# Attention maxima subtracted by a row of ones in the masked keys, with the query copies moved to ScalarE

## The chip, the cores and the metric

The kernel is one program on one core of a Trainium2 chip. A core has TensorE (PE), VectorE (DVE), ScalarE (ACT), GpSimd (POOL) and SyncE (SP), each with its own queue of instructions, and they wait for one another by semaphores. The metric is the device time of one execution in microseconds (us), lower is better.

## The reference

16 batches of 128 tokens with 256 features go through cross-attention with 16 heads of 16 features over 128 context tokens, and then through a layer of 8 experts of which each token uses its best two.

```python
x = x + xattn(layernorm(x), ctx, ctx, wq, bq, wk, bk, wv, bv)   # 16 heads, softmax over keys
x = x + ffn(layernorm(x), Wg, bg, W1, b1, W2, b2)

def xattn(q, k, v, ...):
    scores = einsum('bhqd,bhkd->bhqk', qh, kh) * scale
    return einsum('bhqk,bhkd->bhqd', softmax(scores), vh)

def ffn(x, ...):
    scores, idx = top_k(softmax(x @ Wg + bg), 2)
    scores = scores / (sum(scores) + 1e-8)
    # combine_w: the two scores, spread over 8 experts
    for e in range(8):
        output += (gelu(x @ W1[e] + b1[e]) @ W2[e] + b2[e]) * combine_w[..., e:e+1]
```

## The kernel before

The program has an attention stage over the 16 batches, a short stage in which the token lists of the experts are finished, and an expert stage that gathers rows by these lists. The change touches the first alone, and its start.

Batches run in groups of U = 4: `body(q, last)` is written out for the first and last group, and a hardware loop covers the two between. Inside a group, position u = 0 to 3 is batch b = 4q + u. Each engine has its own `body`, and the order of its instructions is written out by hand. All waits are semaphores.

Heads are packed. Four row groups of 32 partitions on TensorE hold two heads each per chunk c of 128 features; `mask_keys` (ScalarE, line 685) stores the keys twice, once for each head of a pair, with the other head's rows made zero. `scores` (line 432) makes the scores with queries on the partitions, and `row_max` (VectorE, line 866) takes the negated maxima over keys: four reductions of 128x512, one for each row group, into `negmax`. The softmax itself needs the scores with keys on the partitions, so `turn_max` (line 454) transposes the maxima, ScalarE copies them to `negmaxT` (line 691), and `scores_turned` forms the scores again in turned form (line 441) and adds the maxima by a second set of matmuls, with `pick_row` as weights that pick one row for each head (line 447). ScalarE's `exp_probs` (line 713) then takes the exponential, `times_v` (line 461) multiplies by the values with a column of ones for the sum, ScalarE copies the result (line 738), and `turn_o` (line 475) transposes it back.

For a body of batch b, TensorE's order is: turned scores of b, scores of b+1, transposed input of b+2 (402), values of b+1 (414), keys of b+2 (408), times_v of b, queries of b+2 (423), transposed maxima of b+1 (454), transposed second layernorm of b-1 (469), `turn_o` of b (475), at positions 0 and 2 a piece of routing (391, or 380 to 384), router logits of b-1 (481).

VectorE's order is: row maxima of b+1 (866), copy of the queries of b+2 with their bias (`copy_q`, 856), then `residual(b)`: reciprocals of the sums (903), scaled output `att` (905), residual x1 (910), statistics of the second layernorm (913, 915, 917), reading of the logits of b-1 (929), at position 0 the adding of token ids (1076) and at position 2 the products for the ranks (1017), then the wait for GpSimd's power (1324) and the normalised rows (925). Last comes the routing work of the group before, of another size at each position: at u = 3 and in part at u = 2 the one-hot rows `hot_s` and `hot_c` (1065, 1066). In the first group ScalarE and GpSimd also prepare the first expert's weights behind their part of each batch.

The router's logits of all batches stand in one PSUM bank, so TensorE's next scores wait for `logits_read`, and at u = 1 for `ids_added`, at u = 3 for the reading of the ranks.

## Time and profile before

| | |
|---|---|
| median of 3 runs | 444.47 us (444.13 to 450.53) |
| profiled execution, and its span from first to last instruction | 444.12 us, 442.4 us |
| mean granted TensorE clock, as a share of full speed | 0.948 |
| 0 to 25 us (start): busy PE, DVE, ACT | 17.28, 13.14, 10.97 us |
| 25 to 180 us (attention): busy PE, DVE, ACT | 136.84, 111.40, 87.74 us |
| 180 to 200 us (lists): busy PE, DVE, ACT | 7.76, 9.93, 2.57 us |
| 200 to 442 us (experts): busy PE, DVE, ACT | 228.62, 161.87, 132.16 us |

The busy times are those of instructions on the engine; waiting shows as what is left. A matmul in full precision stands in the timeline as two instructions, so 16 matmuls read as x32. A time in brackets with an arrow at a row's end is how long the engine had stood idle before it, and what ended that.

### The profile page before, as it was taken

How to read it: one execution, taken by the hardware profiler on the slowest of the kernel's cores; microseconds unless marked ns; L12 is line 12 of the kernel's file. 1: busy time of each engine (PE TensorE's matmuls, PEld its weight loads, DVE VectorE, ACT ScalarE, POOL GpSimd, SP SyncE). 2: the span in 40 equal slices, each digit the busy share in tenths (PEclk: the TensorE clock that was granted, in tenths of full speed). 3: DMA queues.
4: the chain of work that ended last, by engine and by line, in shares of the span. 5: the costliest groups of instructions: out<-in, count | busy, mean ns of one | idle time of the engine just before them, and what ended most of it. 6: DMA issues, size and time to landing. Idle time of an engine off the chain costs nothing.

```text
span 442.4 us, 12755 instructions
## 1 busy us (share of the span) xinstructions
PE 390.5 (88%) x4378; PEld 365.4 (83%) x4379; DVE 296.3 (67%) x825; ACT 233.4 (53%) x497; POOL 200.9 (45%) x258
## 2 busy tenths in 40 slices
PE   4898989989999965159899999999999999999990
PEld 3787868878888854149799999999999999999990
DVE  4576546777787776828456866866859586866550
ACT  3466764556666442017344844845757474845440
POOL 4255351111111110076644765775766766566732
PEclk9999997999999995559999999999999999999995
DMA  7961111111111011051833173282171713233221
GB/s 217 394 239 39 37 38 37 39 49 48 49 36 27 26 47 29 2 179 62 243 43 50 31 228 58 36 240 47 38 236 28 245 31 50 31 48 48 44 34 15
DMA packets 32279, 37.81 MB, mean 85 GB/s; under 512 B 7220, under 2 KB 28664, under 8 KB 32120
## 3 DMA queue, kind: packets, MB, share of 16 engines
q1 hardware_dynamic: 22592, 26.94, 18.0%
q0 software_dynamic: 9024, 10.16, 13.4%
q8 instruction: 18, 0.29, 0.3%
q10 hardware_dynamic: 632, 0.31, 0.3%
q14 instruction: 13, 0.11, 0.1%
HBM read 28.93 MB, written 10.55 MB: 89 GB/s over the span
## 4 chain that ended last, share of the span: by engine, by line
PE 68%; DVE 13%; issue 9%; POOL 4%; ACT 3%; DMA 2%; POOLq 1%; ACTq 0%; DVEq 0%
PE ps L598 9%; PE ps L599 9%; PE ps L603 9%; PE ps L615 7%; PE ps L616 7%; PE ps L614 7%; DVE negmax L866 4%; PE ps L583 2%; PE ps L408 2%; PE ps L441 2%; PE ps L432 2%; PE ps L414 2%; PE ps L447 2%; PE ps L423 1%; PE ps L475 1%
## 5 line engine op out<-in xcount | busy, mean ns | idle before, releaser
L778 ACT ACTIVATE h_chunk<-ps,bias_now 128x256 f32<-128x256 f32 x168 | 79.2, 475 | 96.2 <-PE ps L603 81.1
L1340 POOL DMA_INDIRECT out<-yw,put_idx x48 | 84.3, 1757 | 28.7 <-issue 19.4
L598 PE MATMUL ps<-xT_hi,w_hi 128*128 128x256 f32 x336 | 87.7, 283 | 1.3 <-ACT xT_hi L814 0.8
L599 PE MATMUL ps<-xT_hi,w_lo 128*128 128x256 f32 x336 | 87.1, 281 | 0.0
L614 PE MATMUL ps<-w_hi,hT_lo 128*128 128x256 f32 x296 | 84.2, 285 | 0.0
L615 PE MATMUL ps<-w_lo,hT_hi 128*128 128x256 f32 x296 | 82.6, 279 | 0.0
L616 PE MATMUL ps<-w_hi,hT_hi 128*128 128x256 f32 x296 | 82.5, 279 | 0.0
L603 PE MATMUL ps<-xT_lo,w_hi 128*128 128x256 f32 x336 | 67.0, 281 | 0.0
L598 PEld LDWEIGHTS ps<-xT_hi,w_hi 128*128 128x128 f32 x336 | 63.9, 190 | 2.4 <-ACT xT_hi L814 1.2
L599 PEld LDWEIGHTS ps<-xT_hi,w_lo 128*128 128x128 f32 x336 | 63.9, 190 | 0.0
L1223 DVE TENSOR_TENSOR hT_lo<-h_chunk,hT_hi 128x512 fp32r<-128x512 f32 x84 | 58.3, 694 | 2.9
L1368 POOL DMA_INDIRECT rows<-token_table,get_idx x44 | 45.5, 1034 | 25.8 <-POOL get_idx L1386 17.0
L615 PEld LDWEIGHTS ps<-w_lo,hT_hi 128*128 128x128 f32 x296 | 55.7, 188 | 0.0
L614 PEld LDWEIGHTS ps<-w_hi,hT_lo 128*128 128x128 f32 x296 | 55.6, 188 | 0.0
L616 PEld LDWEIGHTS ps<-w_hi,hT_hi 128*128 128x128 f32 x296 | 55.5, 187 | 0.0
L713 ACT ACTIVATE pT<-ps 128x512 f32<-128x512 f32 x64 | 33.0, 602 | 36.5 <-PE ps L447 36.5
L603 PEld LDWEIGHTS ps<-xT_lo,w_hi 128*128 128x128 f32 x336 | 51.8, 190 | 0.0
L1221 DVE CAST hT_hi<-h_chunk 128x512 fp32r<-128x512 f32 x84 | 36.2, 431 | 19.3 <-ACT h_chunk L778 19.2
L1235 DVE SCALAR_TENSOR_TENSOR yw<-ps,cw_now,b2w 128x256 f32<-128x256 f32 x42 | 18.4, 480 | 45.5 <-PE ps L616 27.4
L866 DVE TENSOR_REDUCE negmax<-ps 128x4 f32<-128x512 f32 x64 | 39.7, 682 | 6.1 <-PE ps L432 5.9
L1324 POOL TENSOR_TENSOR rstd<-vare,minus_half 128x1 f32<-128x1 f32 x16 | 8.9, 558 | 61.2 <-DVE vare L917 61.2
L1202 DVE TENSOR_TENSOR w_lo<-w_raw,w_hi 128x1024 fp32r<-128x1024 f32 x28 | 33.4, 1219 | 0.3 <-ACT w_hi L704 0.2
(178 smaller groups left out, 670.2 us busy)
## 6 DMA issues: line engine op xcount, KB each, us to landing
w_raw<-in_L_ffn_W SPq DMA_DIRECT2D x16, 1024.0 KB, 7.8
ctxT<-in_ctx SPq DMA_DIRECT2D x16, 128.0 KB, 2.2
out<-x SPq DMA_DIRECT2D x16, 128.0 KB, 1.7
token_table<-xn SPq DMA_DIRECT2D x16, 128.0 KB, 1.7
x_all<-in_x SPq DMA_DIRECT2D x1, 1536.0 KB, 9.2
b_bc<-in_L_ffn_b SPq DMA_DIRECT2D x1, 1024.0 KB, 13.6
out<-yw,put_idx POOLq DMA_INDIRECT x48, 4.0
rows<-token_table,get_idx POOLq DMA_INDIRECT x44, 3.0
```

The lines of the kernel that those rows point to most:

```text
L598: pe.matmul(hidden, w_hi[:, c, :], xT_hi[:, c, :], start=(c == 0), stop=False)
L599: pe.matmul(hidden, w_lo[:, c, :], xT_hi[:, c, :], start=False, stop=False)
L603: m = pe.matmul(hidden, w_hi[:, c, :], xT_lo[:, c, :], start=False, stop=(c == DC - 1))
L614: pe.matmul(y, h_lo_f, w2_hi[par][:, f, :], start=(f == 0), stop=False)
L615: pe.matmul(y, h_hi_f, w2_lo[par][:, f, :], start=False, stop=False)
L616: m = pe.matmul(y, h_hi_f, w2_hi[par][:, f, :], start=False, stop=(f == FC - 1))
L778: act.activation(h_chunk[:, f % 4, :], ps[:, f % 4, 0:ITEM], ACT.Gelu_apprx_tanh, bias=bias_now[par][:, f:f + 1]).then_inc(h_act, 1)
L866: m = dve.tensor_reduce(negmax[:, i, 0:GH], ps[:, i, :].rearrange("p (j n) -> p j n", j=GH), AX_X, ALU.max, negate=True)
L1221: dve.tensor_copy(hT_hi[:, two, :], raw).then_inc(h_hi, 1)
L1223: dve.tensor_tensor(hT_lo[:, two, :], raw, hT_hi[:, two, :].bitcast(F32), ALU.subtract).then_inc(h_sb, 1)
L1340: pool.indirect_dma_start(out_rows, bass.IndirectOffsetOnAxis(put_idx[:, half:half + 1], 0), yw[half][:], None, bounds_check=N - 1, oob_is ...
L1368: pool.indirect_dma_start(rows[half][:], None, table, bass.IndirectOffsetOnAxis(get_idx[:, half:half + 1], 0)).then_inc(gat, 16)
```

## The change

The shift by the maxima goes into the queries. In the masked keys, one row that belongs to the other head of the pair (the first row of each half, which `spare_row` marks) becomes a row of ones: `key_bias` gets a one there, and the scale is zero in that row. The maxima are laid out so that their transposition, now of two tiles of 128x128 into the same bank, puts a head's maximum into just that row. `shift_queries` on VectorE writes `q_shift`, two copies of the queries with the maxima added in the half that is masked for that side (`half_mask`), and `scores_turned` needs one set of matmuls instead of two. The matmuls with `pick_row` and ScalarE's copy of the maxima are gone. The copy of the queries with their bias moves from VectorE to ScalarE, as two activations, at the place where the maxima were copied. In `residual` the reading of logits and what follows it for routing (ids at u = 0, rank products at u = 2) move ahead of the statistics. The one-hot rows stay with VectorE; only a semaphore's name changes.

```diff
             def scores_turned(b, par):
 
+                pe.wait_ge(qs_s, b + 1)
                 for j in range(GH):
                     for i in range(NG):
                         rows32 = slice(i * 32, (i + 1) * 32)
-                        pe.matmul(ps[:, 4 + i, j * P:(j + 1) * P], km[par][rows32, j // 2, j % 2, :],
-                                  qT[par][rows32, j // 2, :], start=(j == 0), stop=False, tile_position=(i * 32, 0))
-                pe.wait_ge(nmT_sb, b + 1)
-                for j in range(GH):
-                    for i in range(NG):
-                        rows32 = slice(i * 32, (i + 1) * 32)
-                        m = pe.matmul(ps[:, 4 + i, j * P:(j + 1) * P], pick_row[rows32, j, :],
-                                      negmaxT[rows32, :], start=False, stop=(j == GH - 1), tile_position=(i * 32, 0))
+                        m = pe.matmul(ps[:, 4 + i, j * P:(j + 1) * P], km[par][rows32, j // 2, j % 2, :],
+                                      q_shift[rows32, j % 2, j // 2, :], start=True, stop=True,
+                                      tile_position=(i * 32, 0))
                         if j == GH - 1:
                             m.then_inc(st_ps, 1)
 
             def turn_max(b):
                 pe.wait_ge(max_s, b + 1)
-                pe.transpose(ps[:, B_NM, 0:P], negmax[:].rearrange("p i r -> p (i r)"), ident[:]).then_inc(nmT_ps, 1)
+                for c in range(DC):
+                    m = pe.transpose(ps[:, B_NM, c * P:(c + 1) * P], negmax[:, c].rearrange("p i r -> p (i r)"),
+                                     ident[:])
+                m.then_inc(nmT_ps, 1)
...
-            def copy_maxT(b):
-                act.wait_ge(nmT_ps, b + 1)
-                act.copy(negmaxT[:], ps[:, B_NM, 0:P]).then_inc(nmT_sb, 1)
+            def copy_q(b, par):
+                act.wait_ge(q_ps, b + 1)
+                for c in range(DC):
+                    m = act.activation(qT[par][:, c, :], ps[:, B_Q, c * P:(c + 1) * P], ACT.Identity,
+                                       bias=bias_cols[:, NE * FC + c:NE * FC + c + 1])
+                m.then_inc(q_sb, 1)
...
-                    if more1:
-                        copy_maxT(b + 1)
+                    if more2:
+                        copy_q(b + 2, u % 2)
...
             normalise(1, 1)
+            copy_q(0, 0)
...
-            def copy_q(b, par):
-                dve.wait_ge(q_ps, b + 1)
-                dve.tensor_tensor(qT[par][:], ps[:, B_Q, 0:D].rearrange("p (c n) -> p c n", c=DC),
-                                  bias_cols[:, NE * FC:NE * FC + DC].unsqueeze(2).to_broadcast([P, DC, P]),
-                                  ALU.add).then_inc(q_sb, 1)
+            def shift_queries(b, par):
+
+                dve.wait_ge(nmT_ps, b + 1)
+                dve.wait_ge(q_sb, b + 1)
+                if not (isinstance(b, int) and b == 0):
+                    dve.wait_ge(st_ps, b * NG)
+                for side in range(2):
+                    m = dve.scalar_tensor_tensor(q_shift[:, side], ps[:, B_NM, 0:D].rearrange("p (c n) -> p c n", c=DC),
+                                                 half_mask[:, 1 - side:2 - side], qT[par][:], ALU.mult, ALU.add)
+                m.then_inc(qs_s, 1)
...
                     if more1:
                         row_max(b + 1)
+                        shift_queries(b + 1, (u + 1) % 2)
                     else:
                         route(q - 1, u)
-                    if more2:
-                        copy_q(b + 2, u % 2)
...
                 dve.tensor_tensor(x1[:], att[:], x_all[:, bass.ds(b, 1), :].rearrange("p o d -> p (o d)"),
                                   ALU.add).then_inc(x1_s, 1)
+                if not initial:
+                    read_logits(b - 1, (u - 1) % U)
+                meanwhile()
                 dve.wait_ge(x1_s, b + 1)
...
-                if not initial:
-                    read_logits(b - 1, (u - 1) % U)
-                meanwhile()
```

On VectorE, a body of the first group (batch 1) has these rows before, from the row maxima to the normalised rows:

```order
L866 TENSOR_REDUCE negmax<-ps 128x4 x4
L856 TENSOR_TENSOR qT<-ps,bias_cols 128x256
L903 RECIPROCAL inv_sum<-ps 128x16
L905 TENSOR_TENSOR att<-ps,inv_sum 128x256
L910 TENSOR_TENSOR x<-att,x_all 128x256
L913 BN_STATS stats<-x 128x6
L915 BN_AGGR mv<-stats 128x2
L917 TENSOR_SCALAR vare<-mv 128x1
L929 TENSOR_TENSOR lg<-ps,bg_bc 128x8
L925 TENSOR_SCALAR xn<-x,mv,rstd 128x256
```

and these in the changed kernel, on the same engine for the same batch:

```order
L872 TENSOR_REDUCE negmax<-ps 128x2x2 x4
L862 SCALAR_TENSOR_TENSOR q_shift<-ps,half_mask,qT 128x256 x2
L909 RECIPROCAL inv_sum<-ps 128x16
L911 TENSOR_TENSOR att<-ps,inv_sum 128x256
L916 TENSOR_TENSOR x<-att,x_all 128x256
L935 TENSOR_TENSOR lg<-ps,bg_bc 128x8
L922 BN_STATS stats<-x 128x6
L924 BN_AGGR mv<-stats 128x2
L926 TENSOR_SCALAR vare<-mv 128x1
L931 TENSOR_SCALAR xn<-x,mv,rstd 128x256
```

The query copy between row maxima and reciprocals has become two shifts, and the reading of the logits stands three rows earlier.

On TensorE, the stretch from the queries' product to the next scores reads so before (batch 1 again):

```order
L423 MATMUL ps<-xnT,wq_sb 128x128 x4
L454 MATMUL ps<-ident,negmax 128x128
L469 MATMUL ps<-ident,xn 128x128 x2
L475 MATMUL ps<-ident,oT_sb 128x128 x4
L481 MATMUL ps<-wg_sb,xn2T 128x8 x2
L441 MATMUL ps<-qT,km 128x128 x16
L447 MATMUL ps<-negmaxT,pick_row 128x128 x16
L432 MATMUL ps<-km,qT 128x256 x8
```

and so in the changed kernel:

```order
L422 MATMUL ps<-xnT,wq_sb 128x128 x4
L450 MATMUL ps<-ident,negmax 128x128 x2
L467 MATMUL ps<-ident,xn 128x128 x2
L473 MATMUL ps<-ident,oT_sb 128x128 x4
L479 MATMUL ps<-wg_sb,xn2T 128x8 x2
L441 MATMUL ps<-q_shift,km 128x128 x16
L431 MATMUL ps<-km,qT 128x256 x8
```

The 16 matmuls with `pick_row` are gone, and the maxima take two transpositions.

## Rows read from the trace of the kernel before

**Rows 1.** The page, part 1: busy time, share of the span, instructions.

```profile
PE 390.5 (88%) x4378; PEld 365.4 (83%) x4379; DVE 296.3 (67%) x825; ACT 233.4 (53%) x497; POOL 200.9 (45%) x258
```

**Rows 2.** Timeline of TensorE from 133.36: start, us, engine, line, operation, shapes.

```profile
133.36 0.33 PE L454 MATMUL ps<-ident,negmax 128*128 128x128 f32 x1 [1.02 <-DVE negmax L866]
...
133.75 0.60 PE L475 MATMUL ps<-ident,oT_sb 128*128 128x128 f32 x4
...
134.92 1.17 PE L441 MATMUL ps<-qT,km 32*128 32x128 f32 x32
135.91 1.07 PE L447 MATMUL ps<-negmaxT,pick_row 32*128 32x128 f32 x32
136.92 1.15 PE L432 MATMUL ps<-km,qT 32*128 32x256 f32 x16
```

**Rows 3.** Timeline of VectorE, 126.5 to 139.3 us.

```profile
126.55 0.28 DVE L1017 TENSOR_TENSOR ohr<-onehot,ps 128x32 f32<-128x32 f32 x2
...
130.83 2.48 DVE L866 TENSOR_REDUCE negmax<-ps 128x4 f32<-128x512 f32 x4
...
134.39 0.26 DVE L903 RECIPROCAL inv_sum<-ps 128x16 f32<-128x16 f32 x1 [0.75 <-PE ps L475]
...
135.34 0.43 DVE L910 TENSOR_TENSOR x<-att,x_all 128x256 f32<-128x256 f32 x1 [0.24 <-DVE att L905]
135.80 0.43 DVE L913 BATCH_NORM_STATS2 stats<-x 128x6 f32<-128x256 f32 x1
...
136.62 0.15 DVE L929 TENSOR_TENSOR lg<-ps,bg_bc 128x8 f32<-128x8 f32 x1
...
139.24 1.28 DVE L866 TENSOR_REDUCE negmax<-ps 128x4 f32<-128x512 f32 x2
```

**Rows 4.** Timeline of TensorE: line 454 in four batches, with the pause before it.

```profile
95.74 0.33 PE L454 MATMUL ps<-ident,negmax 128*128 128x128 f32 x1 [1.02 <-DVE negmax L866]
...
104.73 0.27 PE L454 MATMUL ps<-ident,negmax 128*128 128x128 f32 x1
...
114.25 0.33 PE L454 MATMUL ps<-ident,negmax 128*128 128x128 f32 x1 [0.20 <-DVE negmax L866]
...
123.23 0.33 PE L454 MATMUL ps<-ident,negmax 128*128 128x128 f32 x1
```

**Rows 5.** Groups by line and shape: count, busy us, mean ns, idle before.

```profile
L866 DVE TENSOR_REDUCE negmax<-ps 128x4 f32<-128x512 f32 x64 | 39.7, 682 | 6.1 <-PE ps L432 5.9
...
L685 ACT ACTIVATE km<-ps,key_bias,pair_mask 128x128 f32<-128x128 f32 x64 | 24.2, 465 | 0.3 <-PE ps L408 0.3
...
L1235 DVE SCALAR_TENSOR_TENSOR yw<-ps,cw_now,b2w 128x256 f32<-128x256 f32 x42 | 18.4, 480 | 45.5 <-PE ps L616 27.4 <-DMA out<-yw,put_idx 18.0
...
L856 DVE TENSOR_TENSOR qT<-ps,bias_cols 128x256 f32<-128x256 f32 x16 | 6.7, 419 | 6.0 <-PE ps L423 6.0
...
L691 ACT COPY negmaxT<-ps 128x128 f32<-128x128 f32 x16 | 4.3, 266 | 10.7 <-PE ps L454 10.5
...
L1076 DVE TENSOR_TENSOR ids<-ids,ps 128x128 f32<-128x128 f32 x5 | 1.4, 278 | 0.0
```

**Rows 6.** Timeline of TensorE: line 454 at three more places.

```profile
64.27 0.33 PE L454 MATMUL ps<-ident,negmax 128*128 128x128 f32 x1 [2.07 <-DVE negmax L866]
...
76.29 0.27 PE L454 MATMUL ps<-ident,negmax 128*128 128x128 f32 x1
...
160.49 0.33 PE L454 MATMUL ps<-ident,negmax 128*128 128x128 f32 x1 [1.68 <-DVE negmax L866]
```

**Rows 7.** Two stretches: length, busy us (count) per engine, granted clock, DMA share, GB/s.

```profile
64.90:71.70 6.80, 6.80 (x92) 6.32 (x93) 4.65 (x21) 1.68 (x4) 0.55 (x1) 0.50 0.18 58
160.50:166.40 5.90, 3.78 (x83) 3.33 (x83) 3.98 (x20) 2.61 (x6) 0.55 (x1) 1.00 0.14 47
```

**Rows 8.** Timeline of VectorE at the last batch.

```profile
169.12 0.31 DVE L1066 TENSOR_SCALAR hot_c<-iota_c,col_f,tok 128x128 f16<-128x128 f16 x1
169.54 0.26 DVE L903 RECIPROCAL inv_sum<-ps 128x16 f32<-128x16 f32 x1
```

More of the change, by code:

```diff
@@ L73, in build_xattn_moe @@
         key_bias = sb("key_bias", [P, DC, 2])
-        is_row = sb("is_row", [P, GH])
-        pick_row = sb("pick_row", [P, GH, P])
+        half_mask = sb("half_mask", [P, 2])
+        spare_row = sb("spare_row", [P, 2])
         earlier = sb("earlier", [P, P], BF16)
@@ L109, in build_xattn_moe @@
         v_ext = [sb(f"v_ext{i}", [P, HEADS, VW]) for i in range(2)]
-        negmax = sb("negmax", [P, NG, 32])
-        negmaxT = sb("negmaxT", [P, P])
+        negmax = sb("negmax", [P, DC, NG, 32])
+        q_shift = sb("q_shift", [P, 2, DC, P])
         pT = sb("pT", [P, NG, GH, P])
@@ L219, in build_xattn_moe @@
         keys_ready = sem("key_mask_and_bias_built")
-        rows_ready = sem("row_picks_built")
         v_set = sem("v_ones_written")
@@ L235, in build_xattn_moe @@
         nmT_ps = sem("negmaxT_in_psum")
-        nmT_sb = sem("negmaxT_in_sbuf")
+        qs_s = sem("shifted_queries_done")
         st_ps = sem("shifted_scoresT_in_psum")
@@ L259, in build_xattn_moe @@
         rank_ps = sem("ranks_in_psum")
-        hot_done = sem("onehots_done")
+        hot_done = sem("column_onehots_done")
         ids_ps = sem("ids_in_psum")
@@ L461, in times_v @@
                         m = pe.matmul(ps[i * VW:(i + 1) * VW, B_PV, g * P:(g + 1) * P],
-                                      v_ext[par][:, g * GH + i, :], pT[:, g, i, :], start=True, stop=True,
+                                      v_ext[par][:, g * GH + i, :], pT[:, g, i ^ 1, :], start=True, stop=True,
                                       tile_position=(0, i * VW))
@@ L556, in _ @@
             turn_max(0)
-            pe.wait_ge(rows_ready, 1)
             groups(pe, body)
@@ L761, in _ @@
             normalise(2, 0)
-            copy_maxT(0)
+            copy_q(1, 1)
             groups(act, body)
@@ L865, in row_max @@
                 for i in range(NG):
-                    m = dve.tensor_reduce(negmax[:, i, 0:GH], ps[:, i, :].rearrange("p (j n) -> p j n", j=GH),
+                    m = dve.tensor_reduce(negmax[:, :, i, 0:32:16],
+                                          ps[:, i, :].rearrange("p (c s n) -> p c s n", c=DC, s=2),
                                           AX_X, ALU.max, negate=True)
@@ L1098, in _ @@
             dve.wait_ge(consts, 1)
-            did(dve.tensor_reduce(pair_mask[:], head_mask[:].rearrange("p (i r) -> p r i", r=2), AX_X, ALU.max))
-            did(dve.tensor_reduce(is_row[:], ident[:].rearrange("p (i r) -> p r i", i=NG)[:, 0:GH, :], AX_X, ALU.max))
+            halves = head_mask[:].rearrange("p (i r) -> p r i", r=2)
+            for side in range(2):
+                did(dve.tensor_reduce(pair_mask[:, side:side + 1], halves[:, 1 - side:2 - side, :], AX_X, ALU.max))
+            did(dve.tensor_reduce(spare_row[:], ident[:].rearrange("p (i r) -> p r i", i=NG)[:, 0:32:16, :],
+                                  AX_X, ALU.max))
             dve.wait_ge(bias_ps, 1)
@@ L1103, in _ @@
             settle()
-            dve.tensor_tensor(key_bias[:],
-                              bias_cols[:, NE * FC + DC:NBR].unsqueeze(2).to_broadcast([P, DC, 2]),
-                              pair_mask[:].unsqueeze(1).to_broadcast([P, DC, 2]), ALU.mult).then_inc(keys_ready, 1)
-            dve.tensor_copy(pick_row[:], is_row[:].unsqueeze(2).to_broadcast([P, GH, P])).then_inc(rows_ready, 1)
+            did(dve.tensor_scalar(half_mask[:], pair_mask[:], 1.0 / SCALE, None, ALU.mult))
+            did(dve.tensor_tensor(key_bias[:],
+                                  bias_cols[:, NE * FC + DC:NBR].unsqueeze(2).to_broadcast([P, DC, 2]),
+                                  pair_mask[:].unsqueeze(1).to_broadcast([P, DC, 2]), ALU.mult))
+            settle()
+            dve.tensor_tensor(key_bias[:], key_bias[:], spare_row[:].unsqueeze(1).to_broadcast([P, DC, 2]), ALU.add
+                              ).then_inc(keys_ready, 1)
             dve.wait_ge(x_in[1], 16)
             ln1_stats(1)
-            copy_q(0, 0)
             row_max(0)
-            copy_q(1, 1)
+            shift_queries(0, 0)
             dve.wait_ge(x_in[2], 16)
```

## The prediction

> **What bounds the kernel now.** The page first. TensorE is busy 88% of the span and VectorE 67% [rows 1], but these shares mix two stages, and the change lies in one of them, the attention stage, which fills roughly the first 175 us. What ends there last has to be read from one batch. I call the start of the transposition of the maxima (line 454) T, and the time from one T to the next a lap. The timeline of TensorE around T = 133.36 [rows 2] shows it idle for 1.02 us until VectorE's row maxima were done; everything behind T on TensorE follows at once. The same stretch of VectorE [rows 3] shows the ring that is closed: row maxima 130.83, T 2.53 us later, reciprocals 1.03 us after T (they wait for the four transpositions of the output, which are queued behind T), the residual and its statistics, then the one-hot rows until the next row maxima at 139.24. From T to that start is 5.88 us, and 2.53 us more is the next T at the earliest: 8.41 us. So VectorE with two short hops over TensorE sets the lap, and TensorE's own work sets it only where it has no pause before T.
>
> Four laps make a group, and they differ by the routing work of VectorE in them [rows 4]: from position 3 to 0 8.99 us (no pause of TensorE: TensorE's lap, VectorE alone would take 8.41), 0 to 1 9.52 (pause 0.20), 1 to 2 8.98 (no pause, though VectorE's 2.53 us from the row maxima end there as well), 2 to 3 10.13 (pause 1.02). Sum 37.62 us.
>
> **TensorE, part by part.** Each batch loses 16 matmuls of line 447. From their start at 135.91 to that of line 432 at 136.92 is 1.01 us [rows 2]; with the small gap in it out, I take 0.9. It gains one transposition, 0.33 us at most [rows 4] and, queued right behind its like, an estimate of 0.1 (four of line 475 take 0.60, which is 0.1 for each one that follows [rows 2]). TensorE's lap shrinks by 0.8, and its pauses grow by that much. On a ring closed by VectorE this is cover, not time. The shifted scores now wait for the shifted queries: these are ready 0.48 + 0.88 + about 0.1 = 1.46 us after T (next paragraph), and line 441 started 1.56 us after T as it was [rows 2]. Nothing is lost there, and behind that wait is queued nothing that others need sooner.
>
> **VectorE.** The query copy (0.419 us, line 856 [rows 5]) goes; it lay inside the wait between the row maxima and the reciprocals, so its removal gives nothing. In its place stand two operations of the form that takes 0.480 in line 1235 [rows 5], 0.88 together as neighbours overlap by some 0.08 (four row maxima of 0.682 take 2.48 [rows 3, 5]), the next one starting 0.8 after the first. They start when both transpositions are seen, 0.48 after T (0.27 to 0.33 for the first [rows 4], 0.1 for the second, some 0.1 to be seen). The reciprocals can then start at T + 1.28 in place of T + 1.03: **+0.25 us a lap** (bounds +0.1, if the pair takes a single copy's room more, to +0.45, if nothing overlaps). Nothing hides it, since VectorE had nothing else to do in that place and its ring is the bound.
>
> The reading of the logits (0.15, line 929) stood in the wait for GpSimd's power and now stands between the residual and its statistics. There the dependent step already keeps 0.46 us (135.34 to 135.80) for an operation of 0.43 [rows 3], so a short one fits in part: +0.05 a lap (0 to 0.15). It waits for the logits of TensorE. They are queued ahead of line 441, whose start at T + 1.56 [rows 2] tells when they end, now T + 1.8 at the latest; the residual starts at T + 2.2. No new wait. In lap 0 to 1 the addition of the ids (0.278 [rows 5]) moves along, +0.16 (0 to 0.28); in lap 2 to 3 two products of 0.28 together [rows 3] and a wait for them, +0.3 (0.1 to 0.4). What is moved also is heard by TensorE's next scores sooner, which they need, since they now come 0.9 earlier.
>
> **ScalarE.** It loses the copy of the maxima (0.266 [rows 5]) and gains two activations like those of line 685 (0.465 each [rows 5], 0.75 to 0.93 together). They wait only for the queries' product, which ends before TensorE's pause, so they lie in the pause; behind them stand the copy of the transposed normalised rows and the logits. With a pause of 0.5 us or more that is covered; without one it would cost up to 0.3 a lap.
>
> **The laps after.** 3 to 0: TensorE 8.99 - 0.8 = 8.2, VectorE 8.41 + 0.30 = 8.7, a gain of 0.3 where TensorE was the bound. 0 to 1: 9.52 + 0.18 (the reciprocals there ended a little later than in the other laps) + 0.05 + 0.16 = 9.9. 1 to 2: 9.3. 2 to 3: 10.13 + 0.25 + 0.05 + 0.3 = 10.7. The group takes 38.6, +1.0. The nine laps from T = 76.29 to T = 160.49 [rows 6] are 1-2, 2-3, 3-0, 0-1, twice over, and one 1-2 more: 2 x 1.0 + 0.3 = +2.3.
>
> The lap 64.27 to 76.29 is another matter. TensorE had paused 2.07 us before it, its granted clock was 0.50 for the 6.8 us from 64.9 and it was busy all through [rows 6, 7]. The lap took 12.02, where lap 0 to 1 has 9.3 of TensorE's work: a fall of the clock costs TensorE 2.7 us. TensorE stays the bound here: -0.8. Start-up: the first shifted scores wait for one shift, 0.48 + 0.88 less the 0.9 saved, about +0.45 with no lap to hide it (0 to +0.9, as the query copy of batch 0 now stands in ScalarE's queue behind its normalisation). Tail: the last batch's reciprocals stood at 169.54, when the last one-hot row had just ended (169.12 and 0.31 [rows 8]); TensorE now comes 0.9 sooner, but VectorE comes 0.6 later, +0.5; and the reading of logits and ids is now ahead of the last statistics, +0.2. Behind that, and in the expert stage, no instruction changes.
>
> Sum: 0.45 - 0.8 + 2.3 + 0.5 + 0.2 = **+2.7 us**. The profiled execution took 444.12 (span 442.4 and 1.7 around it), the median of three is 444.47, so nearly the same: 444.1 + 2.7 = 446.8.
>
> **What the longer pauses may start.** In lap 2 to 3 TensorE worked 10.13 - 1.02 = 9.1; now 8.3 of 10.7, a pause of 2.4 us at two places (T near 96 and 134). The pause of 2.07 was followed by the fall of the clock, that of 1.68 before T = 160.49 was not: the granted clock stayed at 1.00 for the 5.9 us from there [rows 6, 7]. So 2.4 lies past the one that fell. A fall there makes TensorE's next lap 8.2 + 2.7 = 10.9 against VectorE's 8.7: +2.2 each. The pause before the last T grows from 1.68 to 2.9; a fall there slows the turns, logits and shifted scores behind it, which VectorE's lateness covers but for about +0.5. As two or three pauses are thin evidence, and one of the same length can be harmless when it lies otherwise among the work, I take one of the two and the tail as likeliest: 446.8 + 2.2 + 0.5 = **449.5 us**; with both it would be 451.7.
>
> The Trainium skill speaks to this, in "TensorE: Matmul & The Clock Gate", Part 1, on HAM oscillation: its falls of the clock come from whole waits for data between bursts of matmuls, not from pauses inside a loop that keeps the array busy otherwise, and by it the changed loop would stay at full rate and take 446.8. By that rule the trace agrees only in part: 1.02 and 1.68 us left the clock alone, but 2.07 us with work close on both sides came right before the fall.
>
> **Rivals.**
> - *No further fall.* VectorE's ring lengthens and nothing else: 446.8. For it: 1.02 and 1.68 us of pause left the clock alone. Chance 0.25.
> - *A fall at each long pause.* The mechanism is the one above at its full price, and it decides as soon as each pause as long as the one before 64.27 does the same: both places (2 x 2.2), the tail (0.5) and one pause of the first group, which also grows by 0.8 (+2.5, as its next lap has little slack): 454.2, more than 2% slower. Chance 0.15, with the upper ends of VectorE's terms in it.
> - *TensorE is the bound after all.* Its rows show no pause in two of four laps. If VectorE's additions hid in the waits, each of some 15 laps would lose 0.8: 444.1 - 12 = 432.1. Against it: the row maxima end exactly at T there as well. Chance 0.04.
> - *VectorE's ring is not longer.* If the pair of shifts costs no more than the wait it fills and the statistics hide the reads, the laps 3 to 0 and the slow one remain as gains: 444.1 - 2 = 442. Chance 0.06.
> - *ScalarE turns late*, its copies holding up the logits: +0.3 on every lap without a pause, of which few remain; it stays inside the ranges.
>
> The forecast (one or both falls) has the remaining 0.5. The range of 8 in 10 goes from 443.5 (the hidden shifts in part) to 454.6 (all falls). Within 2% is about what a measurement of this kernel can tell from no change: 435.6 to 453.4. Faster 0.05, same 0.78, slower 0.17.
>
> **What the changed profile would show.** Right: the reciprocals about 1.28 us after T and no TensorE work between T + 2.7 and the scores; lap 2 to 3 at 10.7 with a pause of 2.4 before T; lap 3 to 0 at 8.7 with a short one; the logits' read between residual and statistics with no wait; one more stretch at clock 0.50 between 76 and 160 us. Wrong: laps of 8.2 throughout (TensorE was the bound), a reciprocal at T + 1.1 (the shifts overlap more), or a pause on VectorE before the read of the logits. What would break the sum is a wait that I took as met, of the shifts for the copied queries above all.

## The result, and the profile after

The changed kernel takes **458.05 us** (median of four, 456.94 to 458.80), the kernel before 447.49 in the same comparison (444.13 to 450.53). The ratio is **1.0295, interval 1.0267 to 1.0322: slower**. It counts fast runs alone and so answers to some 444.9 for the kernel before (its median in the experiments too), since two of its four runs, 450.50 and 450.53, lie at the slower state of 450.3 to 451.3 that later runs show. 449.5 was forecast with a range up to 454.6 and a chance of 0.17 for slower, so the sign was right, the size and the range were not. The profiled execution after took 458.14 with a span of 456.4; before it was 444.12 with 442.4, so 14.0 us of span have to be found. The page, part 1, answers to [rows 1]:

```profile
span 456.4 us, 11831 instructions
PE 386.3 (85%) x3882; PEld 360.0 (79%) x3883; DVE 305.7 (67%) x843; ACT 238.8 (52%) x513; POOL 200.4 (44%) x258
```

TensorE has some 500 matmuls fewer and is busy only 4 us less, in a longer span: more of its work than before ran at the lower clock (mean 0.929, before 0.948). Where time went is read from T again, now line 450. The timeline of TensorE (answers to [rows 4, 6]):

```profile
46.28 0.44 PE L450 MATMUL ps<-ident,negmax 128*128 128x128 f32 x2 [2.13 <-DVE negmax L872]
...
68.13 0.44 PE L450 MATMUL ps<-ident,negmax 128*128 128x128 f32 x2 [2.47 <-DVE negmax L872]
...
99.13 0.44 PE L450 MATMUL ps<-ident,negmax 128*128 128x128 f32 x2 [2.64 <-DVE negmax L872]
...
108.78 0.38 PE L450 MATMUL ps<-ident,negmax 128*128 128x128 f32 x2
...
119.29 0.44 PE L450 MATMUL ps<-ident,negmax 128*128 128x128 f32 x2 [1.90 <-DVE negmax L872]
...
128.64 0.44 PE L450 MATMUL ps<-ident,negmax 128*128 128x128 f32 x2 [1.02 <-DVE negmax L872]
...
139.79 0.44 PE L450 MATMUL ps<-ident,negmax 128*128 128x128 f32 x2 [2.64 <-DVE negmax L872]
...
167.54 0.69 PE L450 MATMUL ps<-ident,negmax 128*128 128x128 f32 x2 [3.23 <-DVE negmax L872]
```

The bracket is the idle time ahead. The pauses grew as foreseen (1.02 became 2.64), but the laps 0 to 1 (108.78 to 119.29) and 2 to 3 (128.64 to 139.79) take 10.51 and 11.15 where 9.9 and 10.7 were forecast. The 14.0 us by stretch (T0 is the T of batch 0; starts of TensorE in both traces):

| stretch | before | after | difference | forecast |
|---|---|---|---|---|
| start to T5 | 64.27 | 68.13 | +3.86 | +0.45 |
| T5 to T6 | 12.02 | 10.49 | -1.53 | -0.8 |
| T6 to T15, nine laps | 84.20 | 88.92 | +4.72 | +2.3, and +2.2 for a fall |
| T15 to the first gathered rows on TensorE | 32.03 | 34.57 | +2.54 | +0.7, and +0.5 for a fall |
| expert stage to the end | 249.88 | 254.29 | +4.41 | 0 |
| sum | 442.4 | 456.4 | +14.0 | +5.35 |

**The granted clock.** A view by stretches of TensorE alone, after (length, busy us, count, granted clock, DMA share, GB/s), answers to [rows 7]:

```profile
14.00:27.00 13.00, 10.49 (x130) 0.87 1.07 381
46.28:56.97 10.69, 10.69 (x115) 0.68 0.12 38
68.13:78.62 10.49, 8.49 (x122) 1.00 0.14 40
99.13:108.78 9.65, 9.41 (x114) 0.82 0.16 43
...
139.79:148.51 8.72, 8.19 (x114) 1.00 0.13 35
167.54:202.11 34.57, 13.62 (x125) 0.50 0.09 25
202.11:222.11 20.00, 17.93 (x133) 0.87 0.39 127
222.11:242.11 20.00, 17.79 (x140) 0.91 0.58 151
```

The granted clock is 1.00 (2.4 GHz) or 0.50 (1.2 GHz), and a mean between them is a stretch that held some of each. It fell behind the first wait for shifted queries (TensorE had idled 1.06 before 19.04), behind the pause of 2.13 and behind the first pause of 2.64, and it was already down when the pause of 3.23 ended (0.50 from 167.54). It did not fall behind 2.47, nor behind the second 2.64: the lap from 139.79 took 8.72 at 1.00, the same code from 99.13 took 9.65 at 0.82. The fall that before had in the lap from 64.27 is gone. So the length of the pause alone does not decide it.

**VectorE's ring.** Around T = 87.98, timeline of VectorE (answers to [rows 3]):

```profile
88.55 0.88 DVE L862 SCALAR_TENSOR_TENSOR q_shift<-ps,half_mask,qT 128x256 f32<-128x256 f32 x2 [0.62 <-PE ps L450]
89.34 0.25 DVE L909 RECIPROCAL inv_sum<-ps 128x16 f32<-128x16 f32 x1
...
90.28 0.43 DVE L916 TENSOR_TENSOR x<-att,x_all 128x256 f32<-128x256 f32 x1 [0.23 <-DVE att L911]
90.63 0.16 DVE L935 TENSOR_TENSOR lg<-ps,bg_bc 128x8 f32<-128x8 f32 x1
90.70 0.27 DVE L1023 TENSOR_TENSOR ohr<-onehot,ps 128x32 f32<-128x32 f32 x2
91.01 0.43 DVE L922 BATCH_NORM_STATS2 stats<-x 128x6 f32<-128x256 f32 x1
```

The pair takes 0.88 and the reciprocals start at T + 1.36, against T + 1.03 before and 1.28 foreseen. The reads ahead of the statistics cost what was foreseen: 90.28 to 91.01 is 0.73 against 0.46, +0.27. The rest of laps 2 to 3 and 0 to 1 is something new. VectorE and, at the same moments, GpSimd (two views, after):

```profile
75.27 0.62 DVE L1065 TENSOR_TENSOR onehot<-codes,code 128x32 f32<-128x32 f32 x1
...
94.96 0.73 DVE L1071 TENSOR_SCALAR hot_s<-iota_s,slot_f 128x128 f16<-128x128 f16 x1
```

```profile
75.11 0.73 POOL L1325 TENSOR_TENSOR v_ext<-v_ext,bv_bc 128x256 f32<-128x256 f32 x1 [2.53 <-ACT v_ext L676]
...
94.88 0.75 POOL L1325 TENSOR_TENSOR v_ext<-v_ext,bv_bc 128x256 f32<-128x256 f32 x1 [2.34 <-ACT v_ext L676]
```

A one-hot row of 0.25 takes 0.73 and ends when GpSimd's addition of the value bias ends (95.63). There are five such places, at 75.27, 94.96, 115.86, 135.62 and 163.87, each with that addition running. In the trace before the addition lay beside the row maxima, and 61.00 was the one instruction it hit (0.81 instead of 0.41); the changed kernel has that one as well, at 64.86.

**The expert stage.** TensorE's turns of the gathered rows, one at the head of each work item; before, then after:

```profile
192.52 1.08 PE L583 MATMUL ps<-ident,rows 128*128 128x128 f32 x4 [6.73 <-issue]
201.76 0.60 PE L583 MATMUL ps<-ident,rows 128*128 128x128 f32 x4
215.79 0.66 PE L583 MATMUL ps<-ident,rows 128*128 128x128 f32 x4 [2.13 <-DMA rows<-token_table,get_idx]
```

```profile
202.11 1.08 PE L580 MATMUL ps<-ident,rows 128*128 128x128 f32 x4 [6.74 <-issue]
212.63 0.66 PE L580 MATMUL ps<-ident,rows 128*128 128x128 f32 x4 [1.31 <-DMA rows<-token_table,get_idx]
226.81 0.66 PE L580 MATMUL ps<-ident,rows 128*128 128x128 f32 x4 [2.21 <-DMA rows<-token_table,get_idx]
```

The first item takes 10.52 against 9.24, with 1.31 of waiting for rows that before did not have. The step from the third turn to the fourth takes 13.33 against 11.80, with the clock at 0.91 in those 20 us where before had 1.00. Three later items took 11.33 before and 11.75 after. That is 1.28 + 1.53 + 1.26 = 4.1 of the 4.41. All of this is from one trace of each kernel.

### The profile page after: what moved, and what is told of

The parts are those of the page before. It is cut to its first block, busy times and chain, and to the rows that moved or that the text cites. A ratio compares the mean times of both kernels' runs of the same rounds, so it can differ in the third digit from the quotient of the medians.

```text
span 456.4 us, 11831 instructions
## 1 busy us (share of the span) xinstructions
PE 386.3 (85%) x3882; PEld 360.0 (79%) x3883; DVE 305.7 (67%) x843; ACT 238.8 (52%) x513; POOL 200.4 (44%) x258
## 4 chain that ended last, share of the span: by engine, by line
PE 60%; DVE 13%; issue 12%; POOL 5%; DMA 4%; ACT 3%; POOLq 1%; ACTq 0%; DVEq 0%
PE ps L595 8%; PE ps L596 7%; PE ps L600 7%; PE ps L613 7%; PE ps L612 7%; PE ps L611 7%; DVE negmax L872 4%; DMA rows<-token_table,get_idx 3%; PE ps L441 2%; PE ps L431 2%; PE ps L580 2%; PE ps L407 2%; PE ps L413 2%; POOL rstd L1335 1%; POOL w_lo L1344 1%
```

## Experiments

Medians; ratios are to the kernel before on the same chip (its median lay between 444.8 and 445.0 in each group of runs). Theories: FALLS (TensorE at clock 0.50), RING (VectorE's chain), and from the second group PORT (VectorE against GpSimd). Line numbers shift by a few where an edit adds lines.

**e1 and e2: fill the pauses.** The function, and its call ahead of `turn_max(b + 1)`; three more calls, of 9, 14 and 22 matmuls, stand in the tail:

```diff
+            def keep_busy(n, bank=B_XT):
+                for _ in range(n):
+                    pe.matmul(ps[:, bank, D:D + P], ident[:], ident[:], start=True, stop=True)
...
                     if more1:
+                        keep_busy(((0, 4, 6, 0) if start else (0, 6, 3, 8) if not last else (0, 3, 10, 0))[u])
                         turn_max(b + 1)
```

> The kernel after, with throwaway matmuls of the identity by itself (128 columns, 0.27 us each at the granted clock 1.0) queued on TensorE in front of its long pauses: 3 to 10 ahead of the transposition of the maxima in the laps where it waited 1.0 to 3.2 us, and 9, 14 and 22 in the waits of the tail. Theory FALLS (a good part of the 14 us is TensorE at granted clock 0.5 in its pauses' wake; the profile after shows three such stretches in the laps, a longer one in the tail, one in the expert stage, where before shows one and a shorter one): most of them go, and the time falls from 458 to 446 to 450, about 3.5 from the laps, 1 to 2 from the tail and 3 to 4 from the expert stage. Theory RING (VectorE's chain alone grew by what is missing): the clock rises but the time stays at 455 or above. If the filler comes too thick, the wait ahead of the transposition goes to zero in some laps and each costs up to 1 us.

> The kernel before with the same throwaway matmuls at the same places. FALLS: the stretch at clock 0.5 in its laps (64.9 to 71.7) goes, worth 1.5 to 2.5, and its expert stage starts at full clock, worth 1 to 3: 439 to 442, and the slow of its two times (450.5) is not seen any more. The gap to the kernel after with filler is then the ring alone: 6 to 9. RING: 444 to 450 as before, gap to the other 10 or more.

e1: **453.41**, ratio 1.0206 (1.0176 to 1.0237). e2: **451.39**, ratio 1.0149 (1.0116 to 1.0182). Neither came to its number. In e1 the falls between T1 and T15 are gone, which is worth 3.3 in the laps as expected; the tail gives 1.4, and the expert stage 0.8 where 3 to 4 was expected. The laps show what each fall had cost:

```profile
55.09:66.16 11.07, 8.31 (x114) 1.00 0.12 38
99.00:105.88 6.88, 6.42 (x102) 1.00 0.23 61
164.62:197.81 33.19, 22.69 (x216) 0.79 0.10 26
197.81:217.81 20.00, 19.25 (x139) 0.83 0.45 130
217.81:237.81 20.00, 17.78 (x139) 0.91 0.57 148
```

T3 to T4 took 8.35 (10.69 after: a fall cost 2.34), T8 to T9 8.73 (9.65: 0.92), all other laps are those of after within 0.1. So undisturbed loop laps of the changed kernel are 8.73, 10.50, 9.35, 11.15, sum 39.73 against 37.62 before: RING is +2.1 a group, not the +1.0 forecast. The filler in the tail did not do its work: the clock still stood at 0.83 and 0.91 in the expert stage. e2 is no clean counterpart, and the expectation overlooked it: before has no pause in most of those laps, so the filler delayed T there (loop laps up to 10.50 and 10.69).

**e3: the reads back.** `read_logits` and `meanwhile()` go behind `vare2`, as before; all else as after.

> The kernel after with the reads of the logits, of the ids and of the ranks put back behind the statistics, where the kernel before has them; everything else as after. Theory READS (moved reads lengthen the ring by 0.05 in each lap, 0.16 where ids are added, 0.3 where rank products are made, 15, 4 and 3 times): 2 to 2.5 us less, 455.5 to 456. Rival NOTHING: they were hidden or only exchange places, 458. Rival FALLS: the pauses change length and a stretch at clock 0.5 comes or goes, each worth 1.5 to 2.5, so anything from 453 to 461, and the laps without a fall tell which.

**451.67**, ratio 1.0169 (1.0138 to 1.0200): 6.4 us less than after, where at most 2.5 of it was expected from the reads alone. Its loop laps, 9.09, 9.84, 9.35, 10.45, have none of the five stalls. The rest of the gain is not all the reads' own: of the 7.2 between the two spans 1.9 is the fall behind T3, which does not come here behind a pause of 1.33, and 0.9 lies in the expert stage. The tail takes 32.04 (32.03 before, 34.57 after), and the clock decides most of that. The pause ahead of T15 is 2.08 here, and the shifted scores behind it still run at full rate. e11 (below) has the same code in the tail and the same pause, but its clock is down from T15 on, and its tail takes 33.65. The shifted scores of the last batch on TensorE, e3, then e11:

```profile
165.60 1.17 PE L441 MATMUL ps<-q_shift,km 32*128 32x128 f32 x32
```

```profile
161.70 2.09 PE L445 MATMUL ps<-q_shift,km 32*128 32x128 f32 x32
```

What the early reads had bought shows too. The timeline of TensorE in lap 3 to 0 has a wait of 0.67 for the logits' read ahead of the next scores:

```profile
101.52 1.15 PE L431 MATMUL ps<-km,qT 32*128 32x256 f32 x16 [0.67 <-DVE lg L935]
```

**e4: only the query copy.** Before, with `copy_q` as two activations on ScalarE.

> The kernel before with only one part of the change: the copy of the queries goes from VectorE to ScalarE (two activations of 128x128, behind the copy of the attention output). Theory HIDDEN: VectorE made that copy while it waited for the attention output anyway, and ScalarE's 0.8 us lies in the time that it waits for the transposed maxima: 444 to 450.5 as before, same. Rival LATE ScalarE: the copy of the transposed maxima that follows on ScalarE comes late and with it the exponentials: up to 0.5 in each of 15 laps, 451 to 455.

**445.35**, ratio 1.0019 (0.9976 to 1.0061). HIDDEN: loop laps 8.99, 9.67, 9.01, 10.13 (8.99, 9.52, 8.98, 10.13 before), and the nine laps from T6 take 84.17, as before.

**e5 and e6: GpSimd's bias addition cut.**

```diff
-                v = v_ext[par][:, :, 0:HD]
-                pool.tensor_tensor(v, v, bv_bc[:].rearrange("p (h n) -> p h n", h=HEADS), ALU.add).then_inc(vb_s, 1)
+                v = v_ext[par][:, 0, 0:1]
+                pool.tensor_tensor(v, v, bv_bc[:, 0:1], ALU.add).then_inc(vb_s, 1)
```

> The kernel after with GpSimd's addition of the value bias cut from 128x256 to one column (work left out: the rest of the value bias is not added); all waits stay. In the profile after this addition (0.73 to 0.76 us) begins together with every one of VectorE's unexplained stalls: 75.11 with the one-hot row that took 0.62 instead of 0.19 at 75.27, 94.88 with 0.73 instead of 0.25 at 94.96, 115.77 with 0.70 at 115.86, 135.53 with 0.73 at 135.62, 163.79 with 0.70 at 163.87. Theory PORT (the two engines keep each other out while GpSimd reads two tiles of SBUF): all five stalls go, laps 0 to 1 and 2 to 3 of the loop shrink by 0.45 to 0.5 each, in all 2.2 to 2.5 us: 455.5 to 456. Rival FETCH (VectorE waits for its instructions at these places of the program): stalls stay, 458.

> The kernel before with the same cut of GpSimd's value bias (the same work left out), as the control. There the addition runs beside the row maxima, which read PSUM alone, and only one instruction at 61.00 (0.81 instead of 0.41) is hit. PORT: 0.4 less at most and otherwise the same, 443.5 to 450. If it gains 2 us or more, the cut itself pays and the run above proves nothing of the stalls.

e5: **444.95**; e6: **435.32**, ratio 0.9788 (0.9723 to 0.9852). The totals mislead: without the bias other experts are chosen, and both run 21 work items instead of 22, an item of 9.1 us less. That alone is most of both gains. The laps decide, since they come ahead of it. In e5 all five stalls are gone. A one-hot row of VectorE that starts 0.08 behind what is left of the addition takes its 0.25, VectorE, then GpSimd:

```profile
94.75 0.25 DVE L1071 TENSOR_SCALAR hot_s<-iota_s,slot_f 128x128 f16<-128x128 f16 x1
```

```profile
94.67 0.21 POOL L1325 TENSOR_TENSOR v_ext<-v_ext,bv_bc 128x1 f32<-128x1 f32 x1 [2.34 <-ACT v_ext L676]
```

The starts of the laps on TensorE:

```profile
107.17 0.44 PE L450 MATMUL ps<-ident,negmax 128*128 128x128 f32 x2 [0.37 <-DVE negmax L872]
...
117.22 0.44 PE L450 MATMUL ps<-ident,negmax 128*128 128x128 f32 x2 [1.46 <-DVE negmax L872]
...
126.58 0.44 PE L450 MATMUL ps<-ident,negmax 128*128 128x128 f32 x2 [1.02 <-DVE negmax L872]
...
137.26 0.44 PE L450 MATMUL ps<-ident,negmax 128*128 128x128 f32 x2 [0.95 <-DVE negmax L872]
```

Laps 0 to 1 and 2 to 3 are 10.05 and 10.68 (10.51 and 11.15 after), lap 1 to 2 stays at 9.36. In e6 the undisturbed loop laps are those of before (9.50, 8.98, 10.13), so the cut itself pays nothing there; lap 3 to 0 takes 10.47, with a fall behind a pause of 1.02 that before passed unharmed. PORT holds, FETCH falls.

**e7: another order on GpSimd, in before.** This has nothing to do with the edit under study; VectorE's waits of 2.18 and 4.36 us in the first group pointed to it.

```diff
-                    if isinstance(q, int) and q == 0 and u > 0:
-                        for j in ([2, 3] if u == 3 else [u - 1]):
-                            low_quarter(j)
                     pool.wait_ge(var2_s, q * U + u + 1)
                     pool.tensor_tensor(rstd2[:], vare2[:], minus_half[:, 0, :], ALU.pow).then_inc(rstd2_s, 1)
                     if isinstance(q, int) and q == 0 and u + 2 < NU:
                         ln1_rstd(u + 3)
+                    if isinstance(q, int) and q == 0 and u > 0:
+                        for j in ([2, 3] if u == 3 else [u - 1]):
+                            low_quarter(j)
```

> The kernel before with another order on GpSimd in the first four turns: the reciprocal root of each turn's variance ahead of the split of the first expert's weights (2.4 us a quarter, two quarters in the last turn), not behind it. In the profile before VectorE waits 2.18 (at 49.96) and 4.36 (at 61.00) for that root. Theory: 1.5 from lap 34.25 to 44.57, 1.5 from 53.36 to 64.27, and a pause of TensorE of 2.07 less, behind which its clock fell (1.5 to 2): 439 to 442, faster than both kernels. Rival: the splits now hold up the value bias of the next turn and with it the products with the values, up to 1.5 each: 443 to 445. It also tells whether the pauses of TensorE bring the clock's falls.

**439.76**, ratio 0.9882 (0.9823 to 0.9940), in the range expected: 1.2% under the kernel before, with an interval clear of 1, and so under both kernels. T2 to T3 goes from 10.32 to 8.78, T4 to T5 from 10.91 to 8.74, and with the pause of 2.07 the fall behind it is gone: T5 to T6 from 12.02 to 9.52, 2.5 us.

**e8: a later start of the expert stage, in before.**

```diff
+            for _ in range(3):
+                did(dve.tensor_copy(att[:], x1[:]))
+                settle(own=True)
+                did(dve.tensor_copy(x1[:], att[:]))
+                settle(own=True)
             route_add(NU)
```

> The kernel before with six copies of 128x256 on VectorE, one behind the other, in front of the last addition of the token ids: the start of the expert stage moves back by 2.5 to 3 us and nothing else changes. Theory START (how the expert stage runs hangs on when it starts against the chip's own clocking and on what the transfers do at that moment, not on the code of the change): the stage, 250 us in the kernel before, takes 1.5 to 4 longer, with a stretch at granted clock 0.5 behind the second wait for gathered rows as in the kernel after: 449 to 451. Rival FIXED (the stage takes the same): 447 to 448, and its +4.4 in the kernel after is then from something else in the change.

**448.02**, ratio 1.0071 (1.0041 to 1.0101). The total lies between the two theories; the profile tells. TensorE in two stretches of 20 us from the first gathered rows on:

```profile
194.57:214.57 20.00, 19.25 (x142) 0.83 0.40 128
214.57:234.57 20.00, 17.63 (x138) 0.91 0.56 150
```

Before has 0.86 and 1.00 in the same two. Third turn to fourth takes 13.35 here (11.80 before, 13.33 after), the first item 9.84 (9.24). Nothing but the start is different, 2.05 later. So the fall behind the second wait for rows, 1.5 us, can come with unchanged code. That a later start brings it, as START has it, is not shown, and the other traces speak against it. e9 and e5 start the stage later still (196.38 and 198.05) and take 11.80 there; e11 starts at 192.45, as before, and e6 at 190.15, and they take 13.35 and 13.27. The fall stands in nine of the fifteen traces, and what decides it stays open. The wait of 1.31 at the second item is not in this run.

**e9: only the moved reads, in before.**

> The kernel before with only one part of the change: the reads of logits, ids and ranks ahead of the statistics of the second normalisation. Theory READS MAKE TWO COSTS (they uncover 0.16 and 0.3 of the wait for GpSimd's root in the laps with ids and rank products, and they push VectorE's routing work into GpSimd's addition of the value bias, 0.45 to 0.5 a time): lap 0 to 1 of the loop goes from 9.52 to 10.0 to 10.2, lap 2 to 3 from 10.13 to 10.6 to 10.9, the others by 0.1 at most, 3 to 5 us in all: 448 to 450. Rival THE BIAS ADDITION IS MISSED here, since without the shifts VectorE is 0.3 earlier: 0.16 and 0.3 only, 446 to 447.5.

**448.98**, ratio 1.0090 (1.0062 to 1.0118). The total is in the range of the theory. Lap 2 to 3 goes from 10.13 to 10.75, lap 0 to 1 from 9.52 to 9.66. VectorE and GpSimd at the same place:

```profile
93.28 0.73 DVE L1066 TENSOR_SCALAR hot_c<-iota_c,col_f,tok 128x128 f16<-128x128 f16 x1
```

```profile
93.17 0.78 POOL L1314 TENSOR_TENSOR v_ext<-v_ext,bv_bc 128x256 f32<-128x256 f32 x1 [3.25 <-ACT v_ext L679]
```

So the bias addition is met in lap 2 to 3 and missed in lap 0 to 1, where VectorE is 0.3 earlier than after: half of each theory. The pause ahead of T12 grew to 1.67 and this time a fall came right behind it, in a lap that otherwise takes 8.8:

```profile
134.82:145.00 10.18, 10.15 (x145) 0.83 0.11 30
```

**e10: one shift.** On top of e3: the first shift is cut to one column, and all score products read the second.

> The kernel after with the reads back (as in the run of that name) and the first of the two shifts of the queries cut to one column; all score products read the other (work left out: half of the heads get a wrong shift, so the routing may differ and the expert stage may have another number of items; only the laps count). Theory SHIFTS: they are what is left of the longer laps (loop laps 9.09, 9.84, 9.35, 10.45 with the reads back, 8.99, 9.52, 8.98, 10.13 before). With one full shift instead of two the last attention output is there as early as the shift, and the reciprocals start at 1.03 to 1.1 behind the transposition, not 1.3: laps within 0.1 of before, 0.2 to 0.3 less each. Rival: laps stay, and something else in the new order (the query copies on ScalarE, the later score products) makes them longer.

Median **442.41**, of no use: 21 items again. The laps fall by 0.2 each, to 8.87, 9.66, 9.13, 10.24 (e3: 9.09, 9.84, 9.35, 10.45), and the reciprocals start at T + 1.10. The shifts are most of what e3 has over before; 0.1 to 0.15 stays in three of the four laps. VectorE around T = 104.48:

```profile
105.13 0.47 DVE L864 SCALAR_TENSOR_TENSOR q_shift<-ps,half_mask,qT 128x256 f32<-128x256 f32 x1
105.58 0.26 DVE L910 RECIPROCAL inv_sum<-ps 128x16 f32<-128x16 f32 x1
```

**e11: e3, with the root first and the first wait filled** (`keep_busy(4, B_O)` between `turn_max(0)` and the groups).

> The kernel after with the reads back, with GpSimd's root ahead of its weight splits (as in the run that beat before), and with four throwaway matmuls of 0.27 us on TensorE between the first transposition of the maxima and the first score products that wait for the shifted queries. Theory: the first lap of the changed kernel (9.1 to 9.2 against 7.6) is long because TensorE waits 1.06 for the first shifted queries and falls to granted clock 0.5 right behind; filled, it takes 7.7 to 8.1. The root saves 3 to 4 as it did in before. In all 444.5 to 447, still 5 above before with the same root order (439.8). Rival: the first lap stays at 9.1, since the fall there comes from the start-up as a whole: 446 to 448.5.

**447.16**, ratio 1.0037 (1.0002 to 1.0073), just above the range. The first lap takes 7.86, not 9.08 to 9.23 as in after, e1, e3 and e5: the fall there belongs to the wait. e10 says the same without filler: with one shift the wait is 0.80, no fall follows, and the lap takes 7.59. The other laps of the first group become 9.65, 8.85, 9.05 and 8.94. A fall at clock 0.50 came later, behind a pause of 1.01, in a lap of 9.92 that takes 9.09 in e3.

**e12 and e7 again.** e12 is e11 with `read_logits` early and the other reads behind the statistics.

> The changed kernel mended in three places: only the read of the logits stays ahead of the statistics, the reads of ids and ranks are behind them again; GpSimd's root ahead of its weight splits; four throwaway matmuls ahead of the first score products. With the reads back, TensorE waited 0.67 for the logits' read in lap 3 to 0 of the loop (scores at 101.52), which with the reads early it did not; with all of them early VectorE ran into GpSimd's bias addition. Theory: loop laps 8.75, 9.9, 9.4, 10.5 (9.09, 9.84, 9.35, 10.46 with all reads back, 8.73, 10.50, 9.35, 11.15 with all early), 1 us less than the run with all reads back and the same two other repairs (447.2): 445.5 to 446.5, still behind before with the root first (439.8), since the two shifts stay in the ring and the later laps bring other falls of the clock. Rival: the logits' read early alone brings VectorE into the bias addition in a lap: 447.5 or more.

> The kernel before with the reciprocal root of each turn ahead of the weight splits on GpSimd once more, beside the run above on the same chip, in five rounds, for a narrower interval and a second profile. Theory: 439 to 441 again, ratio to before 0.985 to 0.99; the laps of the first group 7.6, 8.7, 8.8, 8.9, 8.7 again. Rival (the first run was luck with the clock's falls): 442 to 445.

e12: **450.38**, ratio 1.0117 (1.0082 to 1.0153), worse than e11. The rival came true in part: laps 3 to 0, 0 to 1 and 1 to 2 are as hoped (8.73, 9.90, 9.36), but 2 to 3 takes 11.02 and 11.68. VectorE in the first of them:

```profile
90.83 0.88 DVE L1077 TENSOR_SCALAR hot_c<-iota_c,col_f,tok 128x128 f16<-128x128 f16 x1
```

The gain in lap 3 to 0 moves VectorE into GpSimd's addition, which began at 90.93, 0.1 behind the instruction's start. The second lap has no stall; it has a fall behind a pause of 1.02 (clock 0.71), and so has the lap from T2 (10.69 against 8.85 in e11), behind a pause of 1.73 where e11's 1.72 passed. e7 again: **440.30**, ratio 0.9908 (0.9883 to 0.9933), with the same laps to within 0.03. The tails of these two traces of one kernel differ by 1.49 (33.50 and 32.01): in the first the clock had fallen before the shifted scores (2.09 for line 441), in the second it had not (1.17).

## Why the prediction missed

- **TensorE's saving is cover: right.** Laps with a pause before got none of it. In lap 3 to 0, forecast 8.7, it is 8.72 (139.79 to 148.51).
- **The shifts, +0.25: right, a little low.** T + 1.36 in the loop; e10 gives 0.2 a lap for one of the two.
- **The reads, +0.05, +0.16, +0.3: right as waits (0.27 for the rank products), wrong as the whole price.** The step asked only what the reads do to the statistics behind them. It did not ask what the routing work meets when all of it moves back by half a microsecond: GpSimd's addition, 0.4 to 0.55 in five laps, some 2.4 us in all. Laps 0 to 1 and 2 to 3 were mis-sized by that (10.51 for 9.9, 11.15 for 10.7). Shown by e3, e5, e9 and e12. The profile before had the clue, an instruction of 0.81 beside the addition at 61.00, and the prediction passed over it.
- **ScalarE hidden: right** (e4).
- **The falls: the sum fair by luck, the places wrong.** One new fall at +2.2 was forecast, in lap 3 to 0, and the old one was to stay. Measured are three new ones in the laps (1.35 by e11, 2.34 and 0.92 by e1), and the old one went (2.5 by e7): +2.1 together. Two of the three lie ahead of T5, where the sum had +0.45 and no term for the laps; they are 3.69 of the 3.86 found there. The rule that longer pauses bring falls was too simple: 2.47 and 2.64 passed unharmed, 1.01 was followed by one in e11 and 1.67 in e9. The Trainium skill ("TensorE: Matmul & The Clock Gate", Part 1, on HAM oscillation), weighed in the prediction, has a loop whose matmuls take much longer than its waits stay at full rate; the measured falls speak against it here.
- **The start-up: mis-sized.** +0.45 was for the wait alone. The wait of 1.06 and the fall behind it made the first lap 1.6 longer; filled, 0.28 is left (7.86 against 7.58).
- **The tail, +1.2 with its fall: measured +2.54.** The clock was down when the pause of 3.23 ended, so that all of TensorE's last lap ran at 0.50, not only what follows it. That early fall is worth 1.6 of it, by e11 against e3 (33.65 and 32.04, same code in the tail), where 0.5 was forecast, and 1.49 by the two traces of e7. The other 0.9 (34.57 against 33.65) comes with the early reads and the longer pause, where 0.7 was forecast; it was not split further.
- **"Behind that, and in the expert stage, no instruction changes": the step that failed most, 4.41 of the missing 8.6 us.** It is true of the instructions and false of the time. 1.5 us of it is a fall of the clock that comes with unchanged code as well (e8); what brings it stays open. 1.28 is a wait for gathered rows at the second item, in after, e10 and e12. In e11 the rows came as late (second turns 10.43 behind the first, 10.52 after), but TensorE was at clock 0.64 and waited 0.19. The gather is issued at the same place in each (5.6 behind the first turns), so it takes longer to land there; why was not isolated. The same item varies without a wait too: 10.32 in e3, at clock 0.62. 1.26 is three items at 11.33 instead of 11.75; in the first of them, from 281.33 in before, matmuls follow each other 3.6% closer at the same granted clock. Eight traces of kernels in the form of before have two to five of them, seven in the form of after none or one; why stays open.

The forecast's range ended at 454.6 because it gave the 250 us of the expert stage no term and no bound. A bound for "same code, other time" was missing.

## What to carry to other kernels

When a step moves an engine's work in time, list what the neighbouring engine runs at the new time as well: one of VectorE's elementwise instructions on SBUF tiles that starts beside a GpSimd instruction of the same kind can cost all that is left of that instruction. Work taken from an engine that is not the bound becomes pauses, and pauses of a microsecond or more of TensorE may be paid back at half clock, sometimes in code that the edit never touched. Look first for the long wait in the profile that nobody planned: the order of one GpSimd instruction against weight splits was worth 4.5 to 5.2 us here. And where two versions differ by a microsecond or two at the half clock, take a second trace of one of them: the two traces of e7 differ by 1.49 us in the tail with the same code.

## What the runs showed of the hardware

**VectorE and GpSimd shut each other out for whole instructions.** The strongest case is in e7, GpSimd and VectorE in the first group:

```profile
48.26 2.37 POOL L1333 TENSOR_TENSOR w_lo<-w_raw,w_hi 128x1024 fp32r<-128x1024 f32 x1
```

```profile
48.33 2.45 DVE L925 TENSOR_SCALAR xn<-x,mv,rstd 128x256 f32<-128x256 f32 x1 [0.62 <-POOL rstd L1321]
```

An instruction of 0.41 that starts 0.07 behind GpSimd's takes 2.45 and ends just after it. It goes the other way as well. GpSimd, then VectorE, in the expert stage of after; this copy takes 0.18 or 0.19 in most other places:

```profile
268.46 1.02 POOL L1389 COPY put_next<-put_new 128x2 int32<-128x2 int32 x1 [0.23 <-POOL put_idx L1387]
```

```profile
268.21 1.22 DVE L1213 TENSOR_TENSOR w_lo<-w_raw,w_hi 128x1024 fp32r<-128x1024 f32 x1
```

Row maxima, which read PSUM, are not touched (2.48 for four, with or without the addition beside them), nor are the statistics, which read one tile of SBUF (0.43 at 49.08 in after, inside a split of 2.36). The Trainium skill says so in "SBUF — State Buffer", "Who interferes with whom": the two engines share one pair of ports, it is held for the whole instruction, and VectorE needs it for two inputs from SBUF or in the fast modes that use both ports. These traces agree in each of the places shown. In e12 VectorE's instruction had begun 0.10 ahead of GpSimd's and was held all the same.

**The clock's falls are not settled by the pause ahead of them.** Pauses of 1.01 (e11), 1.02 (e5, e6 and e12), 1.06, 1.67 (e9), 1.73 (e12), 2.07, 2.13, 2.64 and 3.23 us went with a fall to 0.50; most others of 1.02, and 1.68, 1.72 (e11), 1.90, 2.16 (e5), 2.47 and another 2.64, did not. At T15 the same code behind the same pause of 2.08 fell at once in e11 and later in e3. Price of one in a lap: 0.8 to 2.5 us, and nothing where TensorE had the room (e5, lap 2 to 3: 10.68 at clock 0.84, 10.67 at 1.00). With throwaway matmuls in the pauses the clock stood at 1.00 from T1 to T15, and they cost nothing where the pause was longer than they were (e1).
